# Three unread bf16 products at the end of every LSTM slot

## The diff under test

At the end of each of the 128 slots PE issues three more bf16 products with a 128x128 weight and a wide right side: 224 columns in the first 16 slots, 448 in the other 112. They write columns of PSUM banks that nothing reads. They wait for nothing and signal nothing. No product is issued after the last slot.

```diff
         LAG, RNN_FROM = 2, 11
+        DENSE = 3
         l_cp = sem("lstm_cell_psum")
...
+        def keep_clock(eng, c, t):
+
+            free = PS[:, LB[(c + 1) % 2], 288:512] if t < PT else PS[:, (c + 1) % 2, CHB:512]
+            for i in range(DENSE):
+                eng.matmul(free, w("identb"), pick32[:, 0:free.shape[1]], start=False, stop=True,
+                           skip_group_check=True)
...
                         last_pe(eng, t)
                         tail_at(tail_pe, eng, t)
+                        keep_clock(eng, c, t)
```

## The computation

```python
h_next = jnp.tanh(h @ Wh + xw_t)            # L0: a plain RNN over the tokens
...
a = xw_t + prev_h @ Wh                      # L1: LSTM, a is 8 x 512
i = jax.nn.sigmoid(a[:, :Hd])
f = jax.nn.sigmoid(a[:, Hd:2 * Hd])
o = jax.nn.sigmoid(a[:, 2 * Hd:3 * Hd])
g = jnp.tanh(a[:, 3 * Hd:])
next_c = f * prev_c + i * g
next_h = o * jnp.tanh(next_c)
```

## Baseline

| what | value |
|---|---|
| time, median of 3 runs | 783.51 us (783.23 to 784.41) |
| the profiled execution: time, span | 785.76 us, 783.7 us |
| PE, DVE, ACT, POOL busy over the span | 637.6, 588.9, 455.5, 437.0 us |
| the 20 products of the LSTM steps (L1083) | 2540 products, 93.2 us busy |
| granted TensorE clock over the span | 0.763 |
| granted clock, 470 to 475 us, then 480 to 485 us | 1.00, then 0.50 |
| granted clock in every stretch from 480 to 783 us | 0.50 |
| PE, DVE, ACT busy, 600 to 640 us | 36.35, 27.95, 13.96 us |

### One profiled run, no edit

One profiled execution on the slowest core, in us unless ns is written; L12 is line 12 of the kernel. 1 busy time (PEld: TensorE's weight loads), 2 busy tenths in 40 slices (PEclk: granted clock), 3 DMA queues, 4 the chain that ended last, 5 costly groups with the idle time before them and its releaser, 6 DMA issues. The chain is left out here.

```text
span 783.7 us, 15252 instructions
## 1 busy us (share of the span) xinstructions
PE 637.6 (81%) x5408; PEld 498.4 (64%) x5408; DVE 588.9 (75%) x1534; ACT 455.5 (58%) x1120; POOL 437.0 (56%) x369
## 2 busy tenths in 40 slices
PE   6998388877887977877777887989989999898664
PEld 4333155565554755546666776979888888797553
DVE  3422599989999899987998987445767667676756
ACT  2524678988799987996887771353333333333211
POOL 0660499998899989999898963000303213030322
PEclk9999689979999999999899987555555555555555
DMA  9001143323233223331222310000000000000000
GB/s 372 37 0 47 50 118 108 108 68 94 95 107 98 72 82 108 112 96 55 82 95 81 108 68 1 2 3 2 2 3 5 5 3 5 2 6 1 5 5 8
DMA packets 21995, 45.39 MB, mean 58 GB/s; under 512 B 2464, under 2 KB 3616, under 8 KB 21536
## 3 DMA queue, kind: packets, MB, share of 16 engines
q1 hardware_dynamic: 21920, 44.42, 17.4%
HBM read 43.36 MB, written 1.05 MB: 57 GB/s over the span
## 5 line engine op out<-in xcount | busy, mean ns | idle before, releaser
L1144 PE MATMUL PS<-cf,hC 128*128 128x128 f32 x1024 | 150.4, 294 | 20.7 <-POOL hC L1297 13.0
L1144 PEld LDWEIGHTS PS<-cf,hC 128*128 128x128 f32 x1024 | 127.1, 153 | 52.0 <-POOL hC L1297 23.7
L1297 POOL TENSOR_TENSOR hC<-p,Crow 128x1024 f32<-128x1024 f32 x46 | 108.7, 2363 | 23.8 <-DVE p L1338 23.8
L1338 DVE TENSOR_TENSOR_SCAN p<-PS,mid 128x1024 f32<-128x1024 f32 x45 | 102.8, 2286 | 17.1 <-ACT PS L1221 12.4
L1083 PEld LDWEIGHTS PS<-hp,Wh 128*128 128x128 bf16 x2540 | 85.9, 106 | 43.1 <-DVE hp L1790 39.0
L1083 PE MATMUL PS<-hp,Wh 128*128 128x8 f16 x2540 | 93.2, 170 | 24.2 <-DVE hp L1790 21.7
L1267 POOL TENSOR_TENSOR mid<-dtu,Brow 128x1024 f32<-128x1024 f32 x45 | 106.2, 2362 | 11.4 <-DVE dtu L560 11.0
L1754 ACT ACTIVATE gt<-PS 128x32 f32<-128x32 f32 x128 | 25.2, 197 | 131.8 <-PE PS L1083 122.8
L1221 ACT ACTIVATE PS<-dt,Aneg 128x512 f32<-128x512 f32 x134 | 86.7, 680 | 20.2 <-DVE p L1338 12.1
L1338 DVE TENSOR_TENSOR_SCAN p<-mid,PS 128x1024 f32<-128x1024 f32 x41 | 93.1, 2272 | 0.8 <-ACT mid L1221 0.4
L1236 ACT ACTIVATE p<-dtuT,p 128x256 f32<-128x256 f32 x184 | 79.4, 497 | 0.0
(11 more groups left out here) (326 smaller groups left out, 1323.7 us busy)
## 6 DMA issues: line engine op xcount, KB each, us to landing
Crow<-rows_bc SPq DMA_DIRECT2D x68, 256.0 KB, 3.2
Brow<-rows_bc SPq DMA_DIRECT2D x67, 256.0 KB, 3.4
p<-pack SPq DMA_DIRECT2D x1, 4133.0 KB, 16.0
cb<-conb SPq DMA_DIRECT2D x1, 1184.0 KB, 18.4
p<-pack SPq DMA_DIRECT2D x1, 1024.0 KB, 6.8
p<-pack SPq DMA_DIRECT2D x1, 528.5 KB, 3.8
rows_bc<-dtr SPq DMA_DIRECT2D x4, 128.0 KB, 3.2
y<-res SPq DMA_DIRECT2D x8, 64.0 KB, 1.6
```

The costliest lines, as they stand in the source:

```text
L1144: mm = eng.matmul(PS[:, YB[q], at:at + 128], hC[g % RING][:, h, (2 * q + b) * 128:(2 * q + b + 1) * 128], ident, start=(n == 0 and at == 0 ...
L1297: eng.tensor_tensor(hC[g % RING], hst[g % RING], Crow[:, j % CROWS, :].unsqueeze(1).to_broadcast([128, 2, HALF]), ALU.mult)\
L1338: eng.tensor_tensor_scan(flat(hst[g % RING]), a, b, 0.0, ALU.mult, ALU.add).then_inc(s_h, 1)
```

## Forecast, written ahead of the run

The prediction took most LSTM slots to be bound by the recurrence, at the half clock. A raised clock saves 0.15 us a slot, times 128 = 19 us: 783.5 - 19 = 764.5, predicted 765 us, range 748 to 812.

## Measured

Run time went up by 11.1%.

The changed kernel took 872.2 us (864.97 to 873.95, 4 runs) against 783.5 us: 1.1107 times as long, interval 1.1076 to 1.1138, or 89 us more. The forecast was 765 us.

The account below looks back on a forecast made before the run.

Parts of the forecast that it names:

- The wide products raise the clock within a few slots and hold it: In the LSTM loop, at clock 0.50, the added products were expected to raise the clock within the first few slots.
- At the full clock a slot gets 0.15 us shorter, 19 us in all: LSTM recurrence: last eight products from 0.38 to about 0.2 us, late-PE slots lose their delay; 19 us over 128 slots.
- Most slots are bound by the recurrence: In the LSTM loop, the chain from gate activation through h to the last eight products sets most 2.1 us slots.
- The size of what is added: In an LSTM slot, three products of 448 columns take 1.2 us at the half clock, 0.6 us at the full.
- The way to the other side: LSTM loop: clock stays 0.50 or keeps falling back; PE needs 3.1 us in 112 slots, near 890 us; slower 0.30.

## Looking back

### Why the prediction was wrong

The main cause of the 89 us: each slot issues 3 x 0.37 = 1.12 us of streaming on an engine that runs in program order, stays at 1.2 GHz, and had little free time in a slot. With the same three products cut to 16 columns the kernel took 787.2 us, 1.0042 times the time before or 3.3 us more; with their full width 872.2 us.

- **The wide products raise the clock within a few slots and hold it.** This step failed, and it gave the sign. The granted clock was 0.50 from 500 to 800 us. It was reasoned from the Mamba stage, where PE kept 1.00 while busy 2.91 of 5 us; but in the changed kernel PE is recorded as busy 40.00 of 40 us and the clock is 0.50. The recorded busy share does not tell the level. With six products a slot it was 0.99, with four it went up and down, with three it stayed down in the long middle of the stage. Where it was up, it fell with three being issued: at 488 us (of 224 columns there) and at 829 us in the changed kernel, and after about eight slots when six a slot had gone ahead.
- **At the full clock a slot gets 0.15 us shorter, 19 us in all.** This step failed too, and the first one hid it. Eight slots with three products took 16.48 us at the full clock and 16.69 us before the change, 0.03 us a slot; thirteen early slots, with as many columns in six products, took 24.60 us and 25.57, 0.07 us a slot. Over 128 slots, as an estimate from these two, that is 3 to 10 us. The forecast halved the last eight of the 20 products that an LSTM step needs, 0.38 to 0.2 us. At the full clock they took 0.37: 20 such products of 8 columns took 0.48 us in the chain at the full clock and 0.51 at the half clock. For the same reason PE's own work in a slot did not go from 1.9 to 1.0 us but to 0.48 + 0.23 + 0.27 + 0.28 = 1.26. The rest of the recurrence is ACT and DVE work, whose instructions were as long at either level (0.20 us for the gate activation).
- **Most slots are bound by the recurrence**, the way from h through the gates on ACT and DVE to the next h. This was read from one slot and holds for a part. Of the 80 slots from 32 to 112, 24 took 2.00 us, all of it PE's work, and these paid in full for whatever was added: 2.08 us with three products of 16 columns, 2.37 with one of 448, 3.12 with three. They are also where the full clock had something to gain.
- **The size of what is added** was right: three products were put at 1.2 us at the half clock (1.12 in the chain) and 0.6 us at the full one (0.57).
- **The way to the other side**, that the clock stays down and PE needs 3.1 us a slot, was named with its mechanism, and its 890 us were 18 too high. It charged a slot one microsecond; slots 32 to 112 grew by 0.85 us, from 2.13 to 2.98, as PE's free time took up the rest of the 1.12. It was given too small a chance: nothing in the profile showed that the clock would rise, and the range stopped at 812 us.

What stays open: what exactly the chip wants to see before it raises the clock. With six products a slot the clock was up from the start of the stage in the one run of that kernel, and in an execution that began with the same six it was 0.50 from 487 to 534 us, with PE recorded busy all the time. So the products in a slot do not settle the level alone, and what else does was not found. Nor was a full clock tried without the added products, nor with three of 448 columns through the whole stage, so the 3 to 10 us are an estimate from 21 slots.

### What to carry to other kernels

Before paying for a higher TensorE clock, ask what it would shorten: here the wide right sides and the float32 products on the chain of waits, and not the trains of bf16 products of 8 columns. Work added to keep the clock up is charged at the low clock until the clock is up, and if it does not come up the price is paid in full with nothing in return. The clock rows of several executions under the change settle it, as the level differed between executions here; a busy share near 100% doesn't.

### What the runs showed of the hardware

- More added work can be faster: with six products a slot the kernel took 807.8 us (one run, clock 0.99), with three 872.2 (0.50), with four 856.9 to 892.4, and with one 803.9 (0.50).
- A PE that the profile shows busy 296.27 of 300 us, with three 448-column products in every slot, was granted 0.50 throughout.
- Twenty 8-column bf16 products took 0.48 us in the chain at 2.4 GHz and 0.51 us at 1.2 GHz. A float32 product with 8 columns, two recorded instructions, went from 0.43 to 0.23 us.
- The level was not always the same for the same work: with four products a slot the mean clock of a run was between 0.768 and 0.814, and six products of 224 columns a slot were granted 1.00 in one execution (484 to 514 us, PE busy 28.99 of 30 us) and 0.50 in another (487 to 534 us, PE busy 47.00 of 47).
